# Normed rows transposed unsplit and split on the way out of PSUM, and one group norm product moved behind a second-layer tile

**Trace summary.** How to read it: one execution, slowest core, us unless ns; L and a number is a source line. 1 busy time by engine, 2 the same in 40 slices (tenths; PEclk the granted TensorE clock), 3 DMA queues, 4 the chain that set the end, 5 groups by cost and what they waited for, 6 DMA issues and landing times.

```text
span 1787.1 us, 38699 instructions
## 1 busy us (share of the span) xinstructions
PE 1687.0 (94%) x12640; PEld 1510.5 (85%) x12640; DVE 1368.9 (77%) x3295; ACT 869.9 (49%) x1586; POOL 735.2 (41%) x678
## 2 busy tenths in 40 slices
PE   6889999999999999999999999999999999999988
PEld 3778888888888888888888888988888888888877
DVE  3787787887778888777888877878887787787752
ACT  3354544555454455454455545445554544555533
POOL 1444443444443444444344444434444433444320
PEclk9799999999999999999999999999999999999999
DMA  7000000000000000000000000000000000000032
GB/s 209 4 4 12 12 9 11 7 8 12 12 12 9 8 11 8 12 12 11 10 7 12 8 12 12 10 11 7 8 11 12 12 9 7 9 11 12 9 120 78
DMA packets 45092, 34.40 MB, mean 19 GB/s; under 512 B 10320, under 2 KB 40976, under 8 KB 44880
## 3 DMA queue, kind: packets, MB, share of 16 engines
q1 hardware_dynamic: 40976, 29.94, 5.9%
q0 software_dynamic: 4096, 4.20, 1.3%
HBM read 21.24 MB, written 12.88 MB: 19 GB/s over the span
## 4 chain that ended last, share of the span: by engine, by line
PE 70%; DVE 18%; ACT 6%; issue 5%; DMA 1%; DVEq 0%; POOL 0%; ACTq 0%; POOLq 0%
PE resid L930 11%; PE ring L865 7%; PE resid L896 6%; PE ring L918 6%; PE ring L854 5%; PE ring L877 4%; PE ring L920 3%; PE ring L843 3%; PE ring L810 3%; PE ring L907 3%; DVE rot_c L1158 3%; ACT x L641 2%; PE ring L811 2%; DVE rot_s L1159 2%; PE ring L881 2%
## 5 line engine op out<-in xcount | busy, mean ns | idle before, releaser
L504 POOL TENSOR_TENSOR kr<-rot_c,rot_s 128x512 f32<-128x512 f32 x192 | 243.0, 1272 | 313.0 <-DVE rot_s L1154 312.9
L504 POOL TENSOR_TENSOR q_t<-rot_c,rot_s 128x512 f32<-128x512 f32 x192 | 244.4, 1273 | 303.7 <-DVE rot_s L1159 303.7
L930 PE MATMUL resid<-fc,hid 128*128 128x192 f32 x1536 | 286.3, 332 | 0.6 <-ACT hid L655 0.4
L930 PEld LDWEIGHTS resid<-fc,hid 128*128 128x128 f32 x1536 | 247.9, 190 | 17.8 <-ACT hid L655 9.8
L655 ACT ACTIVATE hid<-ring,fc_b 128x512 f32<-128x512 f32 x192 | 132.1, 688 | 163.8 <-PE ring L920 162.2
L1158 DVE TENSOR_TENSOR rot_c<-ring,cos_q 128x512 f32<-128x512 f32 x192 | 132.2, 688 | 103.1 <-ACT rot_s L616 100.4
L865 PE MATMUL ring<-q_t,k_t 128*128 128x128 f32 x1536 | 191.1, 278 | 0.0
L865 PEld LDWEIGHTS ring<-q_t,k_t 128*128 128x128 f32 x1536 | 184.2, 194 | 2.6
L606 ACT ACTIVATE k_t<-ring 128x512 f32<-128x512 f32 x192 | 104.5, 595 | 149.2 <-PE ring L843 149.2
L918 PE MATMUL ring<-x_t,fc_hi 128*128 128x512 f32 x576 | 176.0, 414 | 0.7 <-ACT x_t L649 0.7
L615 ACT ACTIVATE rot_s<-ring 64x512 f32<-64x512 f32 x192 | 114.1, 594 | 118.2 <-PE ring L811 113.5
(11 more groups left out here) (149 smaller groups left out, 3576.6 us busy)
## 6 DMA issues: line engine op xcount, KB each, us to landing
out<-res SPq DMA_DIRECT2D x32, 192.0 KB, 2.0
out<-res SPq DMA_DIRECT2D x32, 96.0 KB
out<-res SPq DMA_DIRECT2D x32, 91.5 KB
emb<-in_table,ids POOLq DMA_INDIRECT x128
sin_q<-in_sin_t SPq DMA_DIRECT2D x6, 256.0 KB, 7.2
sin_k<-in_sin_t SPq DMA_DIRECT2D x3, 512.0 KB, 6.7
sin_k<-in_ain_t SPq DMA_DIRECT2D x4, 384.0 KB, 5.0
sin_q<-in_ain_t SPq DMA_DIRECT2D x4, 384.0 KB, 6.6
```

Of the source, the lines that this page charges most:

```text
L504: nc.gpsimd.tensor_tensor(o, rot_c[:, n % 3, :], rot_s[:, n % 3, :], ALU.add).then_inc(s_rot, 1)
L930: last = mm(hb[t // 2][:, (t % 2) * D:(t % 2 + 1) * D], hid[:, m, t * P:(t + 1) * P], fc2[:, m, :], start=False, stop=m == NF - 1, skip_gr ...
```

**Starting point.**

| what | value |
|---|---|
| time, median of 3 | 1788.53 us (1787.06 to 1788.91) |
| time of the profiled execution | 1788.93 us |
| its span | 1787.1 us |
| TensorE matmul busy | 1687.0 us, 94% |
| TensorE weight load busy | 1510.5 us, 85% |
| VectorE busy | 1368.9 us, 77% |
| ScalarE busy | 869.9 us, 49% |
| GpSimd busy | 735.2 us, 41% |
| granted TensorE clock, 900 to 953 us | 1.00 |
| transposes of the split rows (L907) | 384, 50.2 us busy, idle before 28.3 us |
| split, first half (L1104) on x2 | 32, 35.6 us busy, 1112 ns each |
| split, second half (L1106) on x2 | 32, 30.7 us busy, 959 ns each |
| mask product from PSUM (L1190), 128x512 | 192, 126.3 us busy, 685 ns each |

**Reference program.**

```python
def _layernorm(x, axis=-1, eps=1e-05):
    m = jnp.mean(x, axis=axis, keepdims=True)
    v = jnp.var(x, axis=axis, keepdims=True)
    return (x - m) / jnp.sqrt(v + eps)

# x: (32, 512) token ids; D = 192, H * DV = 384, fc1_w (768, 192), fc2_w (192, 768)
h = embed_table[x] @ proj_up.T
...
# attention: scores with a causal decay mask, out = scores @ V
g = concat.transpose(0, 2, 1).reshape(B, H, DV, T)
mean = jnp.mean(g, axis=(2, 3), keepdims=True)
var = jnp.var(g, axis=(2, 3), keepdims=True)
g = (g - mean) / jnp.sqrt(var + 1e-05)
...
h = h + (normed * gate) @ Wo
...
# feed-forward of the patch tokens; the first 6 rows of a sequence take routed experts instead
patch_out = gelu(patch_tokens @ fc1_w.T + fc1_b) @ fc2_w.T + fc2_b
return h + concatenate([cls_out, patch_out], axis=1)      # on _layernorm(h)
```

**Change tried.** x2_split goes. TensorE transposes the normed rows as they are: columns 0 to 127 into one bank and columns 64 to 191 into a second, 8 transposes instead of 12. ScalarE copies the high part out of both banks (rounded to fp32r; of the second bank only the lower 64 partitions), and VectorE then subtracts that copy from the bank and writes the low part, the one of the second bank onto the 64 partitions left free. The staged first-layer weights change place to match the new order of the rows; the hidden products keep their number and shape. VectorE's part moves from before the states of the first pair to behind the first gate product. The ring keeps three places for these jobs, the third under the name of the second. The group norm product of the second pair goes behind the second tile of the second layer.

```diff
--- before.py
+++ after.py
@@ -54,7 +54,7 @@
     scores = [[("probs_ready", 2 * p + j, 2 * NP, 0) for j in range(2)] for p in range(NP)]
     outs = [("att_ready", p, NP, 0) for p in range(NP)]
     jobs = [value(2), value(3), rotary(1, 0)] + turned[0] + [rotary(1, 1), states[0]]
-    jobs += scores[0] + [gate(0)] + [("x2_t_ready", c, 3, BACK) for c in range(3)] + [rotary(1, 2), outs[0]]
+    jobs += scores[0] + [gate(0)] + [("x2_t_ready", c, 2, BACK) for c in (0, 1, 1)] + [rotary(1, 2), outs[0]]
     jobs += [rotary(1, 3), hidden(0), rotary(2, 0), hidden(1), gate(1), gn(0)] + turned[1] + [states[1]]
     jobs += [hidden(2), rotary(2, 1)] + [("emb_t_ready", k, 2, NEXT) for k in range(2)] + [hidden(3)] + scores[1]
     jobs += [gate(2)] + [("ln1_steps", k, 10, NEXT) for k in (1, 3)] + [hidden(4), rotary(2, 2), outs[1]]
@@ -164,7 +164,6 @@
         ln2_rstd = sb("ln2_rstd", [P, NT])
         ln2_nmr = sb("ln2_nmr", [P, NT])
         x2 = sb("x2", [P, NT, D])
-        x2_split = sb("x2_split", [P, NT, 2 * D], f32r)
         x2_t = sb("x2_t", [P, 3, T], f32r)
         hid = sb("hid", [P, NF, T])
         h2_cls = sb("h2_cls", [NCLS, D])
@@ -239,7 +238,7 @@
         s_ln2 = sem("ln2_steps")
         s_ln2p = sem("ln2_rstd_ready")
         s_x2 = sem("x2_ready")
-        s_x2s = sem("x2_split_ready")
+        s_x2hi = sem("x2_t_high")
         s_x2T = sem("x2_transposed")
         s_x2t = sem("x2_t_ready")
         s_fc1 = sem("fc1_product")
@@ -388,8 +387,8 @@
             load(wo[:, :, :], a["wo"].rearrange("(c p) d -> p c d", p=P), s_const)
             load(fc1_stage[:, 0:F], a["fc1_t"][0:P, :], s_const)
             load(fc1_stage[0:D - P, F:2 * F], a["fc1_t"][P:D, :], s_const)
-            load(fc1_stage[D - P:P, F:2 * F], a["fc1_t"][0:2 * P - D, :], s_const)
-            load(fc1_stage[:, 2 * F:3 * F], a["fc1_t"][D - P:D, :], s_const)
+            load(fc1_stage[D - P:P, F:2 * F], a["fc1_t"][P:D, :], s_const)
+            load(fc1_stage[:, 2 * F:3 * F], a["fc1_t"][0:P, :], s_const)
             load(fc1_b[:, :], a["fc1_b"], s_const)
             load(fc2[:, :, :], a["fc2_t"].rearrange("(c p) d -> p c d", p=P), s_const)
             load(fc2_b[:, :], a["fc2_b"].partition_broadcast(P), s_const)
@@ -635,7 +634,7 @@
             def x2_norm(b):
                 if later(b):
                     act.wait_ge(s_xc, 16 * b)
-                    act.wait_ge(s_x2s, 2 * b)
+                    act.wait_ge(s_x2T, 2 * b)
                 act.wait_ge(s_ln2, 10 * b + 10)
                 for t in range(NT):
                     nc.scalar.activation(x2[:, t, :], hb[t // 2][:, (t % 2) * D:(t % 2 + 1) * D], ACT.Identity,
@@ -644,9 +643,10 @@
             def x2_evac(b):
                 if later(b):
                     act.wait_ge(s_fc1, NF * b)
-                for c in range(3):
-                    act.wait_ge(s_x2T, 3 * b + c + 1)
-                    nc.scalar.activation(x2_t[:, c, :], back_bank(b, "x2_t_ready", c)[:, :], ACT.Copy).then_inc(s_x2t, 1)
+                for c, rows in ((0, slice(0, P)), (1, slice(D - P, P))):
+                    act.wait_ge(s_x2T, 2 * b + c + 1)
+                    nc.scalar.activation(x2_t[rows, c, :], back_bank(b, "x2_t_ready", c)[rows, :], ACT.Copy)\
+                        .then_inc(s_x2hi, 1)
 
             def gelu(b, m):
                 if m == 0 and later(b):
@@ -900,18 +900,17 @@
 
             def turn_x2(b):
 
-                pe.wait_ge(s_x2s, 2 * (b + 1))
-                for c in range(3):
+                pe.wait_ge(s_x2, NT * (b + 1))
+                for c, at in ((0, slice(0, P)), (1, slice(D - P, D))):
                     o = take(pe, b + 1, "x2_t_ready", c)
                     for t in range(NT):
-                        last = nc.tensor.transpose(o[:, t * P:(t + 1) * P], x2_split[:, t, c * P:(c + 1) * P].bitcast(fp32),
-                                                   ident[:, :])
+                        last = nc.tensor.transpose(o[:, t * P:(t + 1) * P], x2[:, t, at], ident[:, :])
                     last.then_inc(s_x2T, 1)
 
             def hidden(b, m):
 
                 if m == 0:
-                    pe.wait_ge(s_x2t, 3 * (b + 1))
+                    pe.wait_ge(s_x2t, 2 * (b + 1))
                 o = take(pe, b + 1, "hidden_ready", m)
                 at = slice(m * P, (m + 1) * P)
                 for c in range(3):
@@ -980,9 +979,9 @@
                     turn_norm(i + 1)
                 if has_back:
                     second_layer(b, 0)
+                if has_back:
+                    second_layer(b, 1)
                 gn_moments(i, 1)
-                if has_back:
-                    second_layer(b, 1)
                 if has_next:
                     project(i + 1, 0, 0, NEXT)
                 turn_keys(i, 2)
@@ -1242,11 +1241,12 @@
                 V.scalar_tensor_tensor(ln2_nmr[:, :], ln2_mv[:, :, 0], -1.0, ln2_rstd[:, :], ALU.mult, ALU.mult)\
                     .then_inc(s_ln2, 1)
 
-            def split_x2(b):
-                dve.wait_ge(s_x2, NT * (b + 1))
-                if later(b):
-                    dve.wait_ge(s_x2T, 3 * b)
-                split(x2_split[:, :, 0:D], x2_split[:, :, D:2 * D], x2[:, :, :], s_x2s, 2 * b)
+            def low_x2(b):
+
+                for c, rows, to in ((0, slice(0, P), (slice(0, P), 2)), (1, slice(D - P, P), (slice(0, D - P), 1))):
+                    dve.wait_ge(s_x2hi, 2 * b + c + 1)
+                    V.tensor_tensor(x2_t[to[0], to[1], :], back_bank(b, "x2_t_ready", c)[rows, :], x2_t[rows, c, :].bitcast(fp32),
+                                    ALU.subtract).then_inc(s_x2t, 1)
 
             def result(b, k):
                 dve.wait_ge(s_fc2, 2 * b + k + 1)
@@ -1263,11 +1263,11 @@
                 if has_back:
                     shift_ln2(b)
                 rotary(i, 1, 1)
-                if has_back:
-                    split_x2(b)
                 states(i, 0)
                 mask(i, 0)
                 gate_product(i, 0)
+                if has_back:
+                    low_x2(b)
                 rotary(i, 1, 2)
                 rotary(i, 1, 3)
                 channel_statistics(i, 0)
@@ -1341,7 +1341,7 @@
             body(B - 1, True, False)
             statistics_ln2(B - 1)
             shift_ln2(B - 1)
-            split_x2(B - 1)
+            low_x2(B - 1)
 
 
             step = [0]
```

More of the change, by code:

```diff
@@ L982, in body @@
                     second_layer(b, 0)
-                gn_moments(i, 1)
                 if has_back:
                     second_layer(b, 1)
+                gn_moments(i, 1)
                 if has_next:
```

**Outcome.** The kernel now needs 2.7% less time.

The changed kernel takes 1739.35 us (median of 4, 1738.05 to 1742.46) against 1788.72 us (1787.06 to 1789.89) in the same comparison: ratio 0.9727, 95% interval 0.971 to 0.9744, so 49.4 us less. The forecast was 1752 us with a range of 1745 to 1763. The profiled execution took 1742.46 us, span 1740.6 us.

The account below looks back on a forecast made before the run. TensorE was taken to bound the kernel. Waits and transposes give 1.15 to 1.2 us a turn, less the product's delay; 31 turns of 1.1 us are 34 us, plus about 2 us tail: 1788.5 - 36 = 1752 us, range 1745 to 1763.

Parts of the forecast that it names:

- Waits of 0.71 us a turn that go: TensorE before the turn (transposes) of the normed rows: its 0.71 us wait for the split's second half goes entirely.
- masks no longer stand behind the split: VectorE in the loop: masks and states of the first pair no longer queue behind the split; no size given.
- Four transposes for 0.44 to 0.51 us: TensorE's turn of the normed rows: 8 transposes instead of 12, saving 0.44 to 0.51 us a turn.
- Nothing added comes onto the path: Loop: VectorE's two subtractions, about 0.69 us, finish before the first hidden product; the first group norm product's 0.79 us wait stays.
- The moved group norm product costs 0 to 0.2 us: Second pair's moments reach VectorE about 2 us later; its idle time absorbs this before the states, losing 0 to 0.2 us.
- The way to the slower side that was named: Later moments push result, rotation and masks 2 us onto TensorE's path: 0.85 us a turn slower, about 1813 us; slower 0.03.
- Tail 2 us: Tail after the loop's turns: the change gives about 2 us there.

**Why the forecast had the right direction and too small a gain.**

The main cause of the 49.4 us is that VectorE's split of the normed rows (2.1 us a turn) is gone from in front of two things that TensorE needs one right after the other: the transposes of those rows, and the states and masks of the first pair. In the loop a turn fell from 52.53 to 50.96 us (medians of the 31 intervals between the first transposes of one sequence and the next). With the split still made in its old place but read by nobody, everything else as changed, the kernel took 1790.27 us, 1.002 of the kernel before, and TensorE stood 1.3 us in each turn for the first mask. Fewer transposes that wait for no split are worth nothing as long as the split stands ahead of the masks.

**Waits of 0.71 us a turn that go: mis-sized; this is the step that failed.** The forecast took 1.1 us a turn for waits and transposes together, of which the waits were TensorE's idle time before the transposes, 0.71 us. They cost 1.16 us: with four idle transposes added to the changed kernel, so that 12 are made again, the turn was 51.37 us against 52.53 before. Two pieces were left out.

- A stop costs more than its idle time. From the start of the last gate product to the first transpose it was 1.11 us before and is 0.23 after, 0.88 us less, where the idle time was 0.72. The idle time counts from the end of the gate product. Without a stop the first transpose starts before that end: the gate product runs from 977.35 to 977.74, the first transpose starts at 977.58. This overlap of 0.16 us is lost with each stop. In the kernel before with nothing changed but the masks put ahead of the split, the same gap was 2.25 us, 2.02 more than after the change, where the idle time was 1.86: again 0.16. The Trainium skill, "TensorE: Matmul & The Clock Gate", section "Step-by-step: what each phase is for", says that TensorE pulls weight loads ahead of matmuls in flight; the trace agrees with it, as the loads of the transposes begin at 977.35 after the change, at the start of the product before them. Before the change they began at 950.38, behind the end of the split.
- The masks came late as well. The query product behind the transposes takes the bank that the first mask reads. Before, that mask ended near 951.7 us and the product started at 951.83, its weight load 0.16 us late for the mask. The forecast had noted that masks no longer stand behind the split, but put no price on it. From the first transpose to the query product 12 transposes took 1.45 us before and 1.23 us where nothing held them: 0.22 us. Of it 0.16 us are the mask: with the masks ahead of the split the same 12 took 1.29 us. The remaining 0.05 us or so lies between the query product and the outputs behind it (0.69 to 0.65 us), which take masks too. The 0.71 us, the 0.16, the 0.22 and this make 1.14 of the 1.16 us.

That piece also says what would have happened to the forecast's own sum in a kernel where the split stayed ahead of the masks: it would have come to nothing, as the run at 1790.27 us shows. The forecast was saved by a side effect that it had left out of the sum.

**Four transposes for 0.44 to 0.51 us: slightly too much.** The four that were saved measured 0.41 us a turn (51.37 against 50.96 us), or 12.3 us in the medians of two kernels that differ by them and by the moved product.

**Nothing added comes onto the path: right.** The two subtractions of VectorE took 1.41 us from 979.01, were done at 980.42, and the first hidden product began at 981.27. The wait before the first group norm product stayed as forecast (0.79 before, 0.76 after).

**The moved group norm product costs 0 to 0.2 us: right.** Put back, it made the kernel 1738.08 us, with a turn of 50.95 us instead of 50.96. The moment step that had taken 0.98 us beside a GpSimd addition took 0.16 us, as forecast. The way to the slower side that was named, a delay of 2 us onto TensorE's path, did not come: VectorE's idle time took it up. It had no idle time left before the result, but still 0.51 us before the states, where it had 0.79 before.

**Tail 2 us: about 1 us.** From the end of the last output projection to the start of the first second-layer product, 18.7 us became 17.7 us. There are fewer transposes and no split, but a subtraction now stands between the last copy and the first hidden product (TensorE waited 1.41 us there). And three of the six groups of hidden products began at the lower clock (granted 0.50 from 1695 to 1699 us, so 1.2 GHz), where two did before: three products took 1.48 us there and 0.86 at full clock.

The sum with measured terms: 1.16 for the waits and 0.41 for the transposes are 1.57 us a turn, 48.7 us in 31 turns, and about 1 us in the tail: 49.7 against the measured 49.4 us. The difference is far below that between executions of one kernel (4.4 us among the four of the changed one). The lower end of the range, 1745 us, left 7 us for a larger gain than forecast; the waits alone, at 1.16 instead of 0.71 us a turn, were worth 14 us more.

**What to carry to other kernels.**

When an operation leaves an engine that stands in front of two consumers, price both: follow what the engine does next and who waits for that. Measure a stop of TensorE from start to start of the products around it, rather than by the idle time of its products, which was 0.16 us too short here; the idle time of the weight loads (1.15 us for a stop that cost 0.88) is too long. And before crediting a removed wait, ask what the next wait behind it is: here the next one, the mask, would have taken back everything had the split not left its place ahead of the masks.

**What the runs showed of the hardware.**

The same VectorE cast, 128x768 from fp32 to fp32r within SBUF, took 1112 ns on average beside GpSimd additions and 638 ns when it ran later, beside GpSimd's gathers alone. Groups of instructions on VectorE, of the kernel before and of the one with the masks ahead of the split:

```profile
L1104 DVE CAST x_split<-x 128x768 fp32r<-128x768 f32 x32 | 35.6, 1112 | 22.4 <-ACT x L641 22.4
```

```profile
L1104 DVE CAST x_split<-x 128x768 fp32r<-128x768 f32 x32 | 20.4, 638 | 1.9 <-ACT x L641 1.9
```

The subtraction behind it, with two fp32 operands, took about 960 ns in both kernels; in neither did a GpSimd addition run beside it. The Trainium skill, "SBUF — State Buffer", section "SBUF: two separate sides", says that VectorE, in its two-port modes or with two inputs in SBUF, and GpSimd share a port pair that one instruction holds to its end while the other is blocked. The slower cast fits this in part: in the timeline of before it starts at 948.19 us, while a GpSimd addition that began at 946.42 still runs until 948.92, and it ends at 949.33. Blocked until 948.92 and then 0.64 us long it would have ended at 949.56, so some of it seems to have been done by then, and no run shows in which mode the cast runs.

The longest stops of TensorE came with a lower granted clock. With stops of 1.86 us a turn for the split the clock was lower in 17 of 31 turns, 0.971 over the whole run. With stops of 1.30 us for the masks or of 0.72 us for the split one turn of the 31 was stretched, and the whole run had 0.989 and 0.987. In the turn looked at closely the clock was still full during the stop, until 162.2 us, and at 0.50 from 164 to 166 us, behind it. One kernel stands for each length of stop, so what decides it stays open.
